# Four-layer kernel on one core: a new order for the opening transfers

## Chip, cores and metric

The kernel runs on one core of a Trainium2 chip. The metric is the device time of one execution in microseconds (us); it was 1640.69 us in the median of three runs (1639.33 to 1642.48).

PE is the matrix engine; DVE, ACT and POOL are the vector, scalar and GpSimd engines. SP issues most transfers, and ACT some: each of the two has a DMA queue of its own.

## What is computed

Input x is 128 batches of 32 channels by 512. Four layers, each a conditioning step and a feed-forward step, are added to x one after the other. The opening belongs to layer 0:

```python
out = lax.conv_general_dilated(x, weight, window_strides=(1,), padding=[(4, 4)],
        dimension_numbers=('NCH', 'OIH', 'NCH'), feature_group_count=4)      # 9 taps, 32 channels
out = out + ctx[:, :, None] + bias[None, :, None]       # ctx = cond_128 @ c_weight.T
x = x + gelu(out @ inter_w + inter_b) @ output_w + output_b                   # 512 -> 2048 -> 512
```

Three further layers (octonion ternary, LoRA routing, quantised) follow; the change leaves them alone.

## The kernel before

The 4096 rows (batch times channel) are 8 groups of four tiles of 128 rows. In layer 0, all matmuls are done with f16 high and low halves, so x, the weights and the intermediate values are each split by a cast (high) and a subtraction (low).

**Opening of group one.** SP loads the four tiles of x (L524) and three weight pieces of 512 KB (`piece`, L526 to L536; 16 pieces pass through five stage slots, even ones of inter_w, odd ones of output_w). DVE splits a tile (`first_split`, L1374 and L1376). SP stores each half, padded to 520 columns, to DRAM (L543) and reads it back in `shift_tile` (L511): four transfers per tile place high and low halves, shifted by 0 and by 1, into `x_shifted` for the convolution. `x_shifted` has two buffers, so the shift for tile m waits until convolution m-2 has read its buffer (`s_cmm`). SP works in order, so what follows a wait is queued behind it.

**Constants.** ACT issues loads for the context and taps (L669), both feed-forward biases (L670, L672). DVE builds the taps (L1388), PE transposes them and the context matrices (L1562 to L1570). The context plus a bias goes out to DRAM (`cond_bias`, L863) and comes back as rows on all partitions (`row_bias`, L868), for groups one and two, since the convolution's result has its rows on the free axis.

**Convolutions of group one.** PE does 80 matmuls of 64 columns for each of four tiles (`cond`, L1474). DVE adds bias and the low part (L1070, L1073), ACT casts (L676) and POOL subtracts (L938). Before the first sum DVE splits two weight pieces, and a third between sums two and three (`weight_low`, L1078; ACT's half is `weight_high`, L681).

**Loop.** For each group, 16 chunks f of 128 hidden features: hidden matmuls (L1440 to L1442), Gelu on ACT (L888), split on DVE and POOL (L1415, L1008), and output matmuls two chunks later. Chunks 6, 8, 10 and 12 hold the convolutions of the next group. In the first group ACT and DVE also split pieces 3 to 15. Chunk f waits for the pieces it reads (`s_wl`). The next group's x is cast at chunk 3, subtracted by POOL (L929), and stored and shifted by `shifted` (L513). Pieces 10 to 15 are issued by SP only after `shifted(1)`.

The layers behind it begin with weights prepared between chunks; their preparation waits for slots of the loop.

Of the kernel before, what the change touches and what calls it, by code (L numbers as in the profile page):

```python
# [7 lines left out]
P = 128  # L8
F32 = mybir.dt.float32
F16 = mybir.dt.float16  # L10
# [9 lines left out]
JB = P // C  # L20
# [95 lines left out]
def allocate(nc, hold):  # L116
# [34 lines left out]
    h.b2 = both.take("b2_rows", [P, D], F32)  # L151
    h.gate = both.take("oct_gate", [P, KD, F1], F16)
    h.up = both.take("oct_up", [P, KD, F1], F16)
    h.down = both.take("oct_down", [P, F1C, D], F16)
    h.tern = both.take("oct_scales", [P, 3], F32)
# [33 lines left out]
    h.ones = a0.take("ones", [P, P], F32)  # L189
    h.sums = a0.take("abs_sums", [P, 6], F32)  # L190
# [150 lines left out]
def layers(nc, a, h, out):  # L341

    with ExitStack() as ctx:
# [28 lines left out]
        s_xp0 = [sem(f"s_xp0{t}") for t in range(GT)]  # L372
        s_xin = [sem(f"s_xin{p}") for p in range(2)]
# [65 lines left out]

        def split_done(m):  # L440

            return L0G + m - GT * L1G // 2 - GT + 1 if m >= GT * L0G + GT else L0G
# [16 lines left out]
        def _(sp):  # L459
# [44 lines left out]
            def shift_tile(n, t):  # L504
                m = GT * n + t
                wait(sp, s_cmm, m - 1)
                for s in range(2):
                    v = h.xpad[s].rearrange("(m j c) d -> m c j d", j=JB, c=C)[m]
                    for k in range(SHIFTS):
                        at = (SHIFTS * s + k) * C  # L510
                        sp.dma_start(x3[at:at + C, m % 2, :, 0:XW - k], v[:, :, k:XW]).then_inc(s_x3[m % 2], 16)  # L511
# [153 lines left out]
        def _(act):  # L665
# [6 lines left out]
            act.dma_start(h.b2[:, :], a["L0_ffn_output_b"].partition_broadcast(P)).then_inc(s_b, 16)  # L672
# [193 lines left out]
            act.wait_ge(s_ctxout, 16)  # L866
            for g in range(2):
                act.dma_start(rowb[:, g, :], h.bias[0].rearrange("(g r) -> g r", r=GR)[g].partition_broadcast(P)  # L868
                              ).then_inc(s_rowb[g], 16)
            for c in range(KD):  # L870
                cond(0, c)
# [32 lines left out]
        def _(pool):  # L904
# [13 lines left out]
            nc.gpsimd.memset(x3[:, :, :, XW - 1:XW], 0.0)  # L918
            for t in xs:
                nc.gpsimd.memset(t[:, :, 0:PAD], 0.0)  # L920
                ins = nc.gpsimd.memset(t[:, :, PAD + D:XW], 0.0)
# [104 lines left out]
        def _(dve):  # L1026
# [18 lines left out]
            def mixed(m, layer, w):  # L1045
                g, t = divmod(w, GT)
                dve.wait_ge(s_cmm, m + 1)
                dve.wait_ge(s_cl, m - 1)
                if layer == 1:
                    dve.wait_ge(s_rowb[g % 2], 16 * ((L0G + g) // 2 + 1))  # L1050
                    bias = rowb[:, g % 2, t * P:(t + 1) * P]
                else:
                    dve.wait_ge(s_rowb2, 16 * (g + 1))
                    bias = h.rowb2[:, t * P:(t + 1) * P]
                nc.vector.tensor_tensor(by_chunk(c32[:, m % 2, :]), by_chunk(mix_bank),
                                        bias.unsqueeze(1).to_broadcast([P, KD, P]), ALU.add).then_inc(s_cread, 1)

            def cond(n, c):
# [7 lines left out]
                dve.wait_ge(s_rowb[n % 2], 16 * (n // 2 + 1))  # L1066
# [305 lines left out]
            def first_split(t):  # L1372
                dve.wait_ge(s_x0[t], 16)
                nc.vector.tensor_copy(xs[0][:, t, PAD:PAD + D], xb[0][:, t, :]).then_inc(s_xh0, 1)  # L1374
# [5 lines left out]
            first_split(0)  # L1380
            first_split(1)
# [15 lines left out]
            first_split(2)  # L1397
# [3 lines left out]
            first_split(3)  # L1401
# [28 lines left out]
        def _(pe):  # L1430
# [31 lines left out]
            def cond(n, c):  # L1462
# [5 lines left out]
                pe.wait_ge(s_x3[m % 2], 64 * (m // 2 + 1))  # L1468
                for k in range(KD):
                    for j in range(JB):  # L1470
                        at = k * 2 * P + j * 2 * C
                        for g in range(STEPS):
                            lo = k * P + SHIFTS * g
                            ins = nc.tensor.matmul(area[:, at:at + 2 * C], x3[:, m % 2, j, lo:lo + P],  # L1474
# [95 lines left out]
            matmul(out_bank[3][:, 0:C], h.embT[:, :], h.cwT[:, :]).then_inc(s_pre, 1)  # L1570
            pe.wait_ge(s_convl, 1)
            for c in range(KD):
                if c == 1:
                    pe.wait_ge(s_ctx, 1)
                wait(pe, s_cread, c - 1)
                cond(0, c)
# [205 lines left out]
```

## Time and profile before

| | before |
|---|---|
| median of 3 runs | 1640.69 us |
| profiled execution | 1637.64 us |
| its span | 1635.6 us |
| mean granted PE clock | 0.973 |
| PE busy | 1516.9 us (93%) |
| first hidden matmul of layer 0 | 43.25 us |

Times in the rows are counted from the span's start. A timeline row is start, duration, engine, line, operation, and in brackets the idle time before it and what ended it. "SPq" and "ACTq" rows are issues of transfers. A row with a count xN merges N neighbours; its duration reaches over all of them.

### The profile page before, as it was taken

How to read it: one execution, taken by the hardware profiler on the slowest of the kernel's cores; microseconds unless marked ns; L12 is line 12 of the kernel's file. 1: busy time of each engine (PE TensorE's matmuls, PEld its weight loads, DVE VectorE, ACT ScalarE, POOL GpSimd, SP SyncE). 2: the span in 40 equal slices, each digit the busy share in tenths (PEclk: the TensorE clock that was granted, in tenths of full speed). 3: DMA queues.
4: the chain of work that ended last, by engine and by line, in shares of the span. 5: the costliest groups of instructions: out<-in, count | busy, mean ns of one | idle time of the engine just before them, and what ended most of it. 6: DMA issues, size and time to landing. Idle time of an engine off the chain costs nothing.

```text
span 1635.6 us, 25610 instructions
## 1 busy us (share of the span) xinstructions
PE 1516.9 (93%) x10442; PEld 806.2 (49%) x10472; DVE 656.3 (40%) x1365; ACT 529.3 (32%) x906; POOL 731.7 (45%) x662
## 2 busy tenths in 40 slices
PE   3889999999999999999999999999999999988772
PEld 3445444545545454454454455555555455565531
DVE  3432213243322442511132337464655647474463
ACT  1323211131311111111142436353644546354432
POOL 1432323324243332424334456565666666565442
PEclk9999989999999999999999999999999999999885
DMA  9331303123040312207030001110101110000000
GB/s 255 90 103 61 92 26 110 46 76 79 1 132 15 98 40 67 79 17 207 1 106 7 10 2 31 39 30 15 49 15 42 29 41 16 14 23 14 15 26 13
DMA packets 107658, 87.34 MB, mean 53 GB/s; under 512 B 51072, under 2 KB 83440, under 8 KB 107543
## 3 DMA queue, kind: packets, MB, share of 16 engines
q1 hardware_dynamic: 100631, 82.74, 17.7%
q10 hardware_dynamic: 6912, 2.96, 0.7%
q8 instruction: 84, 1.38, 0.3%
q14 instruction: 31, 0.25, 0.0%
HBM read 57.34 MB, written 26.94 MB: 52 GB/s over the span
## 4 chain that ended last, share of the span: by engine, by line
PE 81%; DVE 5%; ACT 5%; DMA 3%; issue 2%; POOL 2%; SPq 1%; POOLq 0%; ACTq 0%; DVEq 0%
PE hidden_bank L1623 14%; PE outs_bank L1634 9%; PE outs_bank L1440 8%; PE outs_bank L1442 8%; PE outs_bank L1441 8%; PE hidden_bank L1440 6%; PE hidden_bank L1441 6%; PE hidden_bank L1442 6%; PE aux_bank L1474 4%; PE outs_bank L1705 2%; PE aux_bank L1440 1%; PE aux_bank L1442 1%; PE aux_bank L1441 1%; DMA x_shifted<-x_padded_low 1%; DMA x_padded_low<-x_low 1%
## 5 line engine op out<-in xcount | busy, mean ns | idle before, releaser
L1008 POOL TENSOR_TENSOR hidden_low<-hidden,hidden_high 128x512 f16<-128x512 f32 x128 | 156.2, 1220 | 488.9 <-DVE hidden_high L1415 488.9
L888 ACT ACTIVATE hidden<-hidden_bank,b 128x512 f32<-128x512 f32 x128 | 88.0, 687 | 581.6 <-PE hidden_bank L1442 580.8
L1440 PE MATMUL hidden_bank<-condT_high,w_high 128*128 128x512 f16 x512 | 197.8, 386 | 8.2 <-ACT hidden L888 4.8
L1441 PE MATMUL hidden_bank<-condT_low,w_high 128*128 128x512 f16 x512 | 197.7, 386 | 0.0
L1442 PE MATMUL hidden_bank<-condT_high,w_low 128*128 128x512 f16 x512 | 197.3, 385 | 0.0
L1415 DVE CAST hidden_high<-hidden 128x512 f16<-128x512 f32 x128 | 59.8, 467 | 339.9 <-ACT hidden L888 339.8
L1440 PE MATMUL outs_bank<-w_high,hidden_high 128*128 128x512 f16 x512 | 194.3, 380 | 0.0
L1441 PE MATMUL outs_bank<-w_low,hidden_high 128*128 128x512 f16 x512 | 194.2, 379 | 0.0
L1442 PE MATMUL outs_bank<-w_high,hidden_low 128*128 128x512 f16 x512 | 194.0, 379 | 0.0
L972 POOL TENSOR_TENSOR hidden_low<-hidden,hidden_high 128x512 f16<-128x512 f32 (+3 forms) x99 | 104.0, 1050 | 185.5 <-ACT hidden_high L840 185.4
L1623 PE MATMUL hidden_bank<-condT_high,oct_gate 128*128 128x512 f16 (+3 forms) x396 | 137.8, 357 | 9.9 <-ACT b_rows L827 8.9
L1623 PE MATMUL hidden_bank<-condT_low,oct_up 128*128 128x512 f16 (+3 forms) x396 | 138.8, 359 | 0.0
L1623 PE MATMUL hidden_bank<-condT_high,oct_up 128*128 128x512 f16 (+3 forms) x396 | 138.8, 359 | 0.0
L1623 PE MATMUL hidden_bank<-condT_low,oct_gate 128*128 128x512 f16 (+3 forms) x396 | 137.9, 357 | 0.0
L1634 PE MATMUL outs_bank<-oct_down,hidden_high 128*128 128x512 f16 (+1 forms) x352 | 133.5, 379 | 3.2 <-POOL hidden_low L972 3.2
L1634 PE MATMUL outs_bank<-oct_down,hidden_low 128*128 128x512 f16 (+1 forms) x352 | 133.4, 379 | 0.0
L1351 DVE SCALAR_TENSOR_TENSOR hidden<-hidden_bank,oct_scales,b_rows 128x512 f32<-128x512 f32 (+3 forms) x99 | 68.4, 691 | 119.6 <-PE hidden_bank L1623 96.9
L954 POOL TENSOR_TENSOR condT_low<-cond,condT_high 128x512 f16<-128x512 f32 x60 | 69.3, 1156 | 64.5 <-ACT condT_high L787 64.5
L1474 PE MATMUL aux_bank<-conv_steps,x_shifted 128*128 128x64 f16 x2400 | 77.7, 195 | 16.5 <-DMA x_shifted<-x_padded_low 16.5
L947 POOL TENSOR_TENSOR x_low<-x,x_high 128x512 f16<-128x512 f32 x60 | 69.5, 1158 | 50.4 <-ACT x_high L782 50.4
L1474 PEld LDWEIGHTS aux_bank<-conv_steps,x_shifted 128*128 128x128 f16 x2400 | 76.5, 100 | 23.8 <-issue 17.7
L1440 PEld LDWEIGHTS hidden_bank<-condT_high,w_high 128*128 128x128 f16 x512 | 51.1, 100 | 70.7 <-issue 8.3
(242 smaller groups left out, 2677.7 us busy)
## 6 DMA issues: line engine op xcount, KB each, us to landing
x_between<-x SPq DMA_DIRECT2D x8, 1024.0 KB, 4.3
x<-x_between SPq DMA_DIRECT2D x8, 1024.0 KB, 5.2
out<-x SPq DMA_DIRECT2D x32, 256.0 KB, 2.0
x<-in_x SPq DMA_DIRECT2D x7, 1024.0 KB, 5.4
row_bias<-cond_bias SPq DMA_DIRECT2D x22, 256.0 KB, 3.7
x_shifted<-x_padded_high SPq DMA_DIRECT2D x32, 130.0 KB, 2.5
x_shifted<-x_padded_low SPq DMA_DIRECT2D x32, 130.0 KB, 3.0
x_shifted<-x_padded_high SPq DMA_DIRECT2D x32, 129.8 KB, 2.9
```

The costliest lines, as they stand in the source:

```text
L888: nc.scalar.activation(h32[:, f % 2, :], hid_bank[f % 2][:, :], ACT.Gelu_apprx_tanh, bias=h.b1[:, f:f + 1], scale=1.0 / WS).then_inc(s_act ...
L947: nc.gpsimd.tensor_tensor(xs[1][:, m % GT, PAD:PAD + D], xb[BUFFER[g % GT]][:, t, :], xs[0][:, m % GT, PAD:PAD + D], ALU.subtract).then_in ...
L954: nc.gpsimd.tensor_tensor(low, by_chunk(c32[:, m % 2, :]), high, ALU.subtract).then_inc(s_cl, 1)
L972: nc.gpsimd.tensor_tensor(hid1[1][0:r, f, cols], h32[0:r, f % 2, cols], hid1[0][0:r, f, cols], ALU.subtract).then_inc(s_hl1, 1)
L1008: nc.gpsimd.tensor_tensor(hid[1][:, f % 3, :], h32[:, f % 2, :], hid[0][:, f % 3, :], ALU.subtract).then_inc(s_hl0, 1)
L1351: nc.vector.scalar_tensor_tensor(out=h32[0:r, f % 2, cols], in0=hid_bank[1][0:r, cols], scalar=h.tern[0:r, 1:2], in1=silu[0:r, cols], op0= ...
L1440: nc.tensor.matmul(out_ap, left[0], right[0], start=start and k == 0, stop=False)
L1441: nc.tensor.matmul(out_ap, left[0], right[1], start=False, stop=False)
L1442: ins = nc.tensor.matmul(out_ap, left[1], right[0], start=False, stop=stop and k == end)
L1474: ins = nc.tensor.matmul(area[:, at:at + 2 * C], x3[:, m % 2, j, lo:lo + P], h.conv[:, g, :, :].rearrange("p w o -> p (w o)"), start=g == ...
L1623: ins = nc.tensor.matmul(bank[0:r, cols], w[:, kc, f * P:f * P + r], cT[s][:, UNITS[u][0] % 2, kc, cols], start=kc + s == 0, stop=kc + s = ...
L1634: ins = nc.tensor.matmul(out_bank[o % 2], hid1[s][0:r, f, t * P:(t + 1) * P], h.down[0:r, f, :], start=f + s == 0, stop=f + s == F1C)
```

## The change

1. SP's order: all x tiles, then shifts of tiles 0 and 1, piece 0, shifts 2 and 3, piece 1, the output bias rows (b2, formerly on ACT), pieces 2 to 6.
2. The stores of padded halves of group one move from SP to ACT (`store_tile`). ACT also casts the high halves (`first_high`), and DVE subtracts (`first_low`), all four tiles before the taps.
3. Tiles 2 and 3 of group one get two buffers of their own (`x_shifted_first`, in room later used by the octonion weights). Their shifts wait for no convolution. Buffer counts are adjusted.
4. The bias rows of group one are made on chip: DVE multiplies the transposed context by the transposed weights, element by element (128 x 512), and copies one row of the side bias; PE sums over partitions with two f32 matmuls of ones into the first hidden bank; DVE copies the result. Only group two's rows go by way of DRAM.
5. ACT runs a one-column Gelu ahead of everything else it computes.
6. The splits of weight pieces 0, 1 and 2 are placed later among the first sums: piece 0 behind sum 1, pieces 1 and 2 behind sum 3.

```diff
+            if m in (2, 3):
+                return h.x3b[:, m - 2], s_x3b[m - 2], 64
...
-                wait(sp, s_cmm, m - 1)
+                if m >= GT:
+                    sp.wait_ge(s_cmm, m - 1 if m > GT + 1 else m - 3)
...
-            for p in range(3):
-                piece(p)
-            for t in range(GT):
-                sp.wait_ge(s_xs0, t + 1)
-                for s in range(2):
-                    sp.dma_start(rows(h.xpad[s], 0)[:, t, :], xs[s][:, t, :]).then_inc(s_xp0[t], 16)
-                if t == 1:
-                    sp.wait_ge(s_xp0[0], 32)
-                    shift_tile(0, 0)
-            sp.wait_ge(s_xp0[1], 32)
-            shift_tile(0, 1)
-            piece(3)
-            piece(4)
-            for t in (2, 3):
+            def shift_first(t):
                 sp.wait_ge(s_xp0[t], 32)
                 shift_tile(0, t)
-                piece(3 + t)
+
+            shift_first(0)
+            shift_first(1)
+            piece(0)
+            shift_first(2)
+            shift_first(3)
+            piece(1)
+            sp.dma_start(h.b2[:, :], a["L0_ffn_output_b"].partition_broadcast(P)).then_inc(s_b, 16)
+            for p in range(2, 7):
+                piece(p)
...
-            act.dma_start(h.b2[:, :], a["L0_ffn_output_b"].partition_broadcast(P)).then_inc(s_b, 16)
+            act.wait_ge(s_const, 1)
+            nc.scalar.activation(h.warm[:, :], h.ones[:, 0:1], ACT.Gelu_apprx_tanh)
...
+            def first_high(t):
+                act.wait_ge(s_x0[t], 16)
+                nc.scalar.copy(xs[0][:, t, PAD:PAD + D], xb[0][:, t, :]).then_inc(s_xh0, 1)
+
+            def store_tile(t):
+                act.wait_ge(s_xs0, t + 1)
+                for s in range(2):
+                    v = h.xpad[s].rearrange("(t p) d -> t p d", p=P)[t]
+                    act.dma_start(v, xs[s][:, t, :]).then_inc(s_xp0[t], 16)
+
+            act.wait_ge(s_zero, 1)
+            first_high(0)
+            for t in range(GT):
+                if t + 1 < GT:
+                    first_high(t + 1)
+                store_tile(t)
             act.wait_ge(s_pre, 2)
...
-            weight_high(0)
             act.wait_ge(s_ctx, 1)
             act.dma_start(h.bias[0].rearrange("(b o) -> b o", o=C), h.ctxb[:, :]).then_inc(s_ctxout, 16)
+            cond(0, 0)
+            act.wait_ge(s_ctxout, 16)
+            act.dma_start(rowb[:, 1, :], h.bias[0].rearrange("(g r) -> g r", r=GR)[1].partition_broadcast(P)
+                          ).then_inc(s_rowb[1], 16)
+            weight_high(0)
+            cond(0, 1)
+            cond(0, 2)
+            cond(0, 3)
             weight_high(1)
             weight_high(2)
...
+            nb = GR // C
+            nc.vector.tensor_copy(h32[0:1, 1, :].rearrange("p (b o) -> p b o", o=C),
+                                  h.fside[0:1, :].unsqueeze(1).to_broadcast([1, nb, C]))
+            nc.vector.tensor_tensor(h32[:, 0, :].rearrange("p (b o) -> p b o", o=C),
+                                    h.embT[:, 0:nb].unsqueeze(2).to_broadcast([P, nb, C]),
+                                    h.cwT[:, :].unsqueeze(1).to_broadcast([P, nb, C]), ALU.mult).then_inc(s_ctxin, 1)
...
-            weight_low(0)
-            weight_low(1)
+            dve.wait_ge(s_ctxmm, 1)
+            nc.vector.tensor_copy(rowb[:, 0, :], hid_bank[0][:, :]).then_inc(s_rowb_first, 1)
             cond(0, 0)
             cond(0, 1)
-            weight_low(2)
+            weight_low(0)
             cond(0, 2)
             cond(0, 3)
+            weight_low(1)
+            weight_low(2)
...
+            pe.wait_ge(s_ctxin, 1)
+            nc.tensor.matmul(hid_bank[0][:, :], h.ones[:, :], h32[:, 0, :], start=True, stop=False)
+            nc.tensor.matmul(hid_bank[0][:, :], h.ones[0:1, :], h32[0:1, 1, :], start=False, stop=True).then_inc(s_ctxmm, 1)
             pe.wait_ge(s_convl, 1)
```

## Rows read from the trace of the kernel before

**Rows 1.** Busy time, share of the span and instructions, from the page.
```profile
PE 1516.9 (93%) x10442; PEld 806.2 (49%) x10472; DVE 656.3 (40%) x1365; ACT 529.3 (32%) x906; POOL 731.7 (45%) x662
```
**Rows 2.** Chain that ended last, 0 to 100 us: start, duration, what.
```profile
0.80 3.11 DMA x<-in_x
...
6.24 8.12 DMA x_padded_low<-x_low
...
15.68 4.52 DMA x_shifted<-x_padded_low
...
94.93 5.73 DMA stage<-in_L_ffn_inter_w
```
**Rows 3.** Timeline of PE, the four first convolutions, and later f32 matmuls.
```profile
20.34 4.42 PE L1474 MATMUL aux_bank<-conv_steps,x_shifted 128*128 128x64 f16 x80 [8.79 <-DMA x_shifted<-x_padded_low]
25.45 2.69 PE L1474 MATMUL outs_bank<-conv_steps,x_shifted 128*128 128x64 f16 x80 [0.69 <-DMA x_shifted<-x_padded_low]
30.86 2.49 PE L1474 MATMUL aux_bank<-conv_steps,x_shifted 128*128 128x64 f16 x80 [2.72 <-DMA x_shifted<-x_padded_low]
35.83 4.04 PE L1474 MATMUL outs_bank<-conv_steps,x_shifted 128*128 128x64 f16 x80 [2.47 <-DMA x_shifted<-x_padded_low]
...
204.23 3.68 PE L1434 MATMUL aux_bank<-mix_weights,attT 8*128 8x512 f32 x4
```
**Rows 4.** Timeline of all engines, from the fourth convolution to the first hidden matmul.
```profile
39.90 0.69 DVE L1070 TENSOR_TENSOR cond<-outs_bank,row_bias 128x512 f32<-128x512 f32 x1 [5.09 <-PE outs_bank L1474]
...
41.35 0.62 ACT L676 CAST condT_high<-cond 128x512 f16<-128x512 f32 x1 [5.89 <-DVE cond L1073]
42.05 1.15 POOL L938 TENSOR_TENSOR condT_low<-cond,condT_high 128x512 f16<-128x512 f32 x1 [5.35 <-ACT condT_high L676]
...
43.25 0.61 PE L1440 MATMUL hidden_bank<-condT_high,w_high 128*128 128x512 f16 x1 [3.39 <-POOL condT_low L938]
```
**Rows 5.** Timeline of ACT: the b2 issue and the two table loads.
```profile
3.15 6.19 ACTq L672 DMA_DIRECT2D b_rows<-in_L_ffn_output_b  x1
9.38 1.28 ACT L859 ACT_TABLE_LOAD   x1 [9.38 <-issue]
...
47.64 1.28 ACT L888 ACT_TABLE_LOAD   x1 [5.67 <-PE hidden_bank L1442]
```
**Rows 6.** DMA issues in 0 to 60 us: count, size, median us to landing.
```profile
stage<-in_L_ffn_inter_w SPq DMA_DIRECT2D x5, 512.0 KB, 7.8
...
x<-in_x SPq DMA_DIRECT2D x1, 1024.0 KB, 9.3
...
x_padded_low<-x_low SPq DMA_DIRECT2D x4, 130.0 KB, 7.0
...
x_shifted<-x_padded_low SPq DMA_DIRECT2D x4, 129.8 KB, 5.0
```
**Rows 7.** DMA issues over the whole span, from the page.
```profile
out<-x SPq DMA_DIRECT2D x32, 256.0 KB, 2.0
...
x_shifted<-x_padded_low SPq DMA_DIRECT2D x32, 130.0 KB, 3.0
```
**Rows 8.** Timeline of PE at chunk 6 of the first group.
```profile
77.94 0.25 PE L1474 MATMUL aux_bank<-conv_steps,x_shifted 128*128 128x64 f16 x3 [1.89 <-DMA x_shifted<-x_padded_low]
```
**Rows 9.** Waits of PE, 43 to 260 us: total, times, longest.
```profile
PE hidden_bank L1440 <- ACT hidden L888: 4.8, 1, 4.8
```
**Rows 10.** Timelines of DVE and POOL, opening and first group.
```profile
4.47 0.69 DVE L1376 TENSOR_TENSOR x_low<-x,x_high 128x512 f16<-128x512 f32 x1
...
8.86 1.32 DVE L1388 TENSOR_TENSOR tapin<-tapw,tapmask 32x160 f32<-32x160 f32 x4 [2.63 <-DMA fside_rows<-in_fside_S]
...
61.21 6.65 POOL L929 TENSOR_TENSOR x_low<-x,x_high 128x512 f16<-128x512 f32 x4
```
**Rows 11.** Timeline of SP: two issues of shifts.
```profile
29.34 0.91 SPq L511 DMA_DIRECT2D x_shifted<-x_padded_low  x2
```
**Rows 12.** Stretch of the first hidden matmuls: length, busy of each engine, granted clock, DMA share.
```profile
43.20:46.40 3.20, 3.15 (x8) 1.19 (x9) 0.00 (x0) 0.00 (x0) 0.00 (x0) 0.50 0.00 0
```

More of the change, by code:

```diff
@@ L151, in allocate @@
     h.b2 = both.take("b2_rows", [P, D], F32)
+    opening = Room(nc, both.at)
+    h.x3b = opening.take("x_shifted_first", [P, 2, JB, XW], F16)
     h.gate = both.take("oct_gate", [P, KD, F1], F16)
@@ L154, in allocate @@
     h.down = both.take("oct_down", [P, F1C, D], F16)
+    assert opening.at <= both.at
     h.tern = both.take("oct_scales", [P, 3], F32)
@@ L189, in allocate @@
     h.ones = a0.take("ones", [P, P], F32)
+    h.warm = a0.take("warm", [P, 1], F32)
     h.sums = a0.take("abs_sums", [P, 6], F32)
@@ L372, in layers @@
         s_xp0 = [sem(f"s_xp0{t}") for t in range(GT)]
+        s_x3b = [sem(f"s_x3b{t}") for t in range(2)]
+        s_ctxin, s_ctxmm, s_rowb_first = sem("s_ctxin"), sem("s_ctxmm"), sem("s_rowb_first")
         s_xin = [sem(f"s_xin{p}") for p in range(2)]
@@ L438, in columns, with row_bias_in, shifted_rows @@
             return slice(P * UNITS[u][1], P * (UNITS[u][1] + UNITS[u][2]))
+        def row_bias_in(n):
+            return 16 * (n // 2 + n % 2)
+        def shifted_rows(m):
+            if m in (2, 3):
+                return h.x3b[:, m - 2], s_x3b[m - 2], 64
+            return x3[:, m % 2], s_x3[m % 2], 64 * (m // 2 + 1 if m < 2 else m // 2)
         def split_done(m):
@@ L505, in shift_tile @@
                 m = GT * n + t
-                wait(sp, s_cmm, m - 1)
+                if m >= GT:
+                    sp.wait_ge(s_cmm, m - 1 if m > GT + 1 else m - 3)
+                dst, done, _ = shifted_rows(m)
                 for s in range(2):
@@ L510, in shift_tile @@
                         at = (SHIFTS * s + k) * C
-                        sp.dma_start(x3[at:at + C, m % 2, :, 0:XW - k], v[:, :, k:XW]).then_inc(s_x3[m % 2], 16)
+                        sp.dma_start(dst[at:at + C, :, 0:XW - k], v[:, :, k:XW]).then_inc(done, 16)
             def shifted(n):
@@ L860, in _ @@
                 "p (g o) -> p g o", o=C)).then_inc(s_convh, 1)
-            weight_high(0)
             act.wait_ge(s_ctx, 1)
             act.dma_start(h.bias[0].rearrange("(b o) -> b o", o=C), h.ctxb[:, :]).then_inc(s_ctxout, 16)
+            cond(0, 0)
[6 more added lines that the diff above has]
+            cond(0, 3)
             weight_high(1)
             weight_high(2)
[L866 to L871, printed above, removed]
             def mlp_in(l, part):
@@ L918, in _ @@
             nc.gpsimd.memset(x3[:, :, :, XW - 1:XW], 0.0)
+            nc.gpsimd.memset(h.x3b[:, :, :, XW - 1:XW], 0.0)
             for t in xs:
@@ L1049, in mixed @@
                 if layer == 1:
-                    dve.wait_ge(s_rowb[g % 2], 16 * ((L0G + g) // 2 + 1))
+                    dve.wait_ge(s_rowb[g % 2], row_bias_in(L0G + g))
                     bias = rowb[:, g % 2, t * P:(t + 1) * P]
@@ L1065, in cond @@
                 wait(dve, s_cl, m - 1)
-                dve.wait_ge(s_rowb[n % 2], 16 * (n // 2 + 1))
+                if n == 0:
+                    dve.wait_ge(s_rowb_first, 1)
+                else:
+                    dve.wait_ge(s_rowb[n % 2], row_bias_in(n))
                 out = c32[:, s, :].rearrange("p (k j o) -> p k j o", k=KD, j=JB)
@@ L1370, in second, with first_low @@
                 late(SECOND + slot)
-            def first_split(t):
-                dve.wait_ge(s_x0[t], 16)
-                nc.vector.tensor_copy(xs[0][:, t, PAD:PAD + D], xb[0][:, t, :]).then_inc(s_xh0, 1)
+            def first_low(t):
                 dve.wait_ge(s_xh0, t + 1)
@@ L1379, in _ @@
             dve.wait_ge(s_zero, 1)
-            first_split(0)
-            first_split(1)
+            for t in range(GT):
+                first_low(t)
             dve.wait_ge(s_in, 64)
@@ L1396, in _ @@
             nc.vector.tensor_copy(h.cwT[:, :], out_bank[1][:, 0:C]).then_inc(s_emb, 1)
-            first_split(2)
+            dve.wait_ge(s_emb, 2)
+            nb = GR // C
[4 more added lines that the diff above has]
+                                    h.cwT[:, :].unsqueeze(1).to_broadcast([P, nb, C]), ALU.mult).then_inc(s_ctxin, 1)
             dve.wait_ge(s_convh, 1)
@@ L1467, in cond @@
                 area = conv_area(m)
-                pe.wait_ge(s_x3[m % 2], 64 * (m // 2 + 1))
+                rows, done, count = shifted_rows(m)
+                pe.wait_ge(done, count)
                 for k in range(KD):
@@ L1473, in cond @@
                             lo = k * P + SHIFTS * g
-                            ins = nc.tensor.matmul(area[:, at:at + 2 * C], x3[:, m % 2, j, lo:lo + P],
+                            ins = nc.tensor.matmul(area[:, at:at + 2 * C], rows[:, j, lo:lo + P],
                                                    h.conv[:, g, :, :].rearrange("p w o -> p (w o)"), start=g == 0,
@@ L1574, in _ @@
                     pe.wait_ge(s_ctx, 1)
+                    pe.wait_ge(s_rowb_first, 1)
                 wait(pe, s_cread, c - 1)
```

1 line of the change is left out of this document (removed).

## Prediction

> **What bounds the kernel now.** I read the busy table first: the tensor engine (PE) works 93% of the span [rows 1]. So only stretches where PE stands still, or runs slowly, can give time. The chain that ended last, read from its start, shows such a stretch at the beginning. The input lands at 3.91 us, the padded copy of the first tile takes 8.12 us to land, the shifted copy 4.52 us more [rows 2], and the first convolution starts at 20.34 us [rows 3]. Each of the four is 80 matmuls. They start at 20.34, 25.45, 30.86 and 35.83 us, so about 5 us apart although a fast one takes 2.49 us [rows 3]. Behind the fourth comes a fixed tail: two additions, a cast and a subtraction, and the first hidden matmul starts at 43.25 us [rows 4]. From there to 260 us PE waits for little: 4.8 us once [rows 9] and 1.89 us once [rows 8]. What matters is therefore how much earlier than 43.25 us the first hidden matmul can start, and whether a later wait takes the time back.
>
> Why is the copy slow? Around it lie 1.5 MB of weight pieces (three of 512 KB) issued before it and 256 KB of output bias. A 130 KB store of low halves lands in a median 7.0 us in the first 60 us, a shifted low copy in 5.0 us [rows 6]; over the whole run the latter takes 3.0 us, and a 256 KB output store 2.0 us [rows 7]. SP also waits in order: the two shifts for tiles 2 and 3 wait on a convolution, because only two buffers exist.
>
> **Part by part.** *1. ACT's opening.* The five small loads stay; the b2 load, which held ACT for 6.19 us, moves to SP. A Gelu table load of 1.28 us stands at 3.15 us in its place, where one stood at 9.38 us before; the second one at 47.64 us goes [rows 5]. The latter gives nothing: while ACT loads, PE has the next chunk of 12 matmuls to do. Gelu and casts then run from one table, as the casts behind 47.64 us needed no further load. So ACT is free at about 4.7 us (3.15 + 1.28 + an estimated 0.2 for one column). The Trainium skill, "ScalarE: Activation LUTs", What ACT_TABLE_LOAD costs, gives about 2.66 us with the drain for a switch. By it, ACT would be free 1.4 us later and the gain would be 11.8 us instead of 13.2; here the load row has 1.28 us and the activation begins 1.30 us after the load's start, so the trace speaks against it.
>
> *2. Splitting and storing.* ACT casts (0.62 us each [rows 4]) and DVE subtracts (0.69 us [rows 10]). Cast 0 ends at 5.3, subtraction 0 at 6.05. ACT then issues two stores at about 0.45 us each (two shift issues of SP take 0.91 us [rows 11]). Its order is cast 0, cast 1, stores 0, cast 2, stores 1, cast 3, stores 2, stores 3. The first stores go at 6.05 and 6.5 us, the second at 7.6, the third at 9.15, the fourth at 10.05; cast 3 ends at 9.15 and subtraction 3 at 9.85. Landing without the weights: lower bound 2.0 us (the 256 KB output store [rows 7]), upper bound 8.12 us [rows 2]. I take 2.9 us, near the uncontended rows, since only 0.8 MB of input is ahead. Tile 0 is in memory at 9.4 us, against 14.36.
>
> *3. Shifts.* Four issues, the last beginning about 1.3 us after the first, landing 3.0 us [rows 7] to 5.0 us [rows 6], taken as 3.5: tile 0 is ready at 9.4 + 1.3 + 3.5 = 14.2 us. Shift 1 is issued 11.1 to 12.8, piece 0 at 12.8, shift 2 from 13.3 to 15.0, shift 3 from 15.0 to 16.7. Nothing waits for a convolution any more. Even at a landing of 5.9 us, which is a little above the 5.0 us of the crowded opening, tile 2 is ready at 20.5 and tile 3 at 22.2. The Trainium skill, "DMA: Bandwidth & Descriptors", Issuing engines are not separate DMA queues, says that issuing from two engines saves only the issue time because all share the same DMA engines. By it the second queue would be worth only the first pair of issues, under 1 us, and the rest must come from the order; my sum agrees with that split.
>
> *4. Constants and the bias rows.* DVE now does all four subtractions before the tap products. These take 1.32 us [rows 10]: 9.85 to 11.2. Copying two transposes, 0.45 us, leads to 11.65. The added work is a copy of one row and a 128x512 product: I take 0.5 + 0.7 us (a 128x512 operation on DVE is 0.69 us), so 12.85 us. Then PE does two f32 matmuls of 512 columns. Four f32 matmuls of 512 columns take 3.68 us [rows 3], thus 0.88 us apiece. The first convolution of before ran its 80 matmuls in 4.42 us, against 2.49 at full rate, so a young PE is near half rate; two matmuls then take 1.75 to 3.5 us. I take 3.5, nearest to the opening row: 16.35 us. They stand ahead of convolution 0 on PE, so 16.35, not 14.2, is its start. That is 4.0 us before the old 20.34. DVE's 0.69 us copy to SBUF ends at 17.05, before the first addition.
>
> *5. The convolutions.* Number 0 follows directly on busy matmuls: 2.7 us as the second of before (2.69), bounds 2.49 and 4.42. It ends at 19.05. Then 2.5 us each without waits: ends 21.6, 24.1 and 26.6. Checks: convolution 2 needs the sums of number 0 (two DVE operations, 1.4 us, done 20.5), number 3 those of number 1 (23.0). DVE's weight_low(0) stands before sum 2; it needs ACT's 1.05 us weight_high(0), hence piece 0, landed at 12.8 + 7.8 [rows 6] = 20.6. ACT is at it from 21.5 to 22.6, DVE from 23.0 to 24.2, sum 2 ends at 25.7: nobody waits. The tail from the fourth convolution to hidden was 43.25 - 39.87 = 3.38 us; so hidden starts at 30.0 us. **Gain 13.2 us.** The first matmuls of before were at the granted level 0.50, that is 1.2 GHz, until 46.4 us, behind 3.4 us of standing still [rows 12]. The stand before hidden is as long now, so this cost stays.
>
> *6. The rest.* weight_low(1) and (2) move behind sum 3: ACT's part runs to about 30.8 and DVE's to 32.2 us. Hidden chunk 2 asks for them after 24 matmuls, 8 of them at 0.43 us and the others at 0.22 as before: 30.0 + 7 = 37 us, cover 5 us. The b2 issue on SP costs 0.45 us, up to 6.19 if it is held as on ACT [rows 5]; then pieces 2 to 4 are issued at 24 instead of 18 and land near 32. The cover bears it. The next group's input (1 MB) is issued near 31.4, landing 9.3 us [rows 6], at 41; its cast came at 59.0 us, ahead of POOL's subtraction at 61.21 [rows 10], thus 15.8 us behind hidden's start: 45.8 us. Behind that stand POOL's 6.65 us and a round trip that already ends 1.89 us late [rows 8]: if the 4.8 us of cover went, each further microsecond would cost one. The 4.8 us wait in chunk 10 stays: piece 10 goes out only after the shifts that wait for a convolution in chunk 8, lands 5.73 us later [rows 2], and is split. Both ends move together. Relaxing the wait of tile 4's shift gains nothing, as its data come later than the semaphore. Extra memset and 0.2 us of other small work are hidden.
>
> Sum: the profiled execution takes 1637.64 us, 2.04 around its span of 1635.6, and becomes 1624.4. The median of before lies 3.05 above that execution, hence 1640.7 - 13.2 = **1627.5 us**.
>
> **Rivals.** *A, transfers stay slow.* All 16 DMA engines are shared, so stores, shifts and piece 0 still collide. With 7.0 us for the store and 5.0 for a shift, tile 0 is ready at 6.5 + 7.0 + 1.3 + 5.0 = 19.8 and hidden starts at 19.8 + 2.7 + 7.5 + 3.4 = 33.4 or later: gain 9.8 at most, 1631 us. For it: medians of the crowded opening. Against: the weights that crowded it now come later.
> *B, the opening of before was only cover.* The time returns later: the weight ring or the second group's input becomes late, as in step 6, by the full gain. About 1639 us. For it: pieces 5 to 7 lose about 12 us of lead. Against: covers of 4.8 and 5 us.
> *C, slower.* The b2 issue and the queue behind it delay piece 2. ACT takes weight_high(2) ahead of the first Gelu, and PE's chunk 2 waits for that Gelu. It decides only once piece 2 lands beyond 35 us, and is a loss against before beyond about 49 us. With b2 taking 12 us for the issue and 18 for piece 2 that would be 17.5 + 12 + 18 = 47.5; it would have to be somewhat worse again, for 1645 us. The rows give 6.19 and 7.8, so it is unlikely.
> *D, more.* PE's f32 matmuls at 0.88 us and convolution 0 at 2.49 remove 2 us: gain 15.2, 1625.5.
>
> **Chances.** Forecast with D (gain 10.5 to 15.5, a little beyond) 0.66, A 0.22, B 0.08, C 0.04. The range takes in D with 2 us of scatter at its low end, and most of A at its high end: 1623.5 to 1633. A measurement of this kernel can tell about 0.2%, 3.3 us. Faster by more holds the forecast, A and a third of B: 0.91; within it 0.05; slower 0.04.
>
> **What would show it.** PE's timeline: the two f32 matmuls near 13 us, convolution 0 near 16, the four without gaps, hidden at 30. The landing of x_padded_low at about 3 us. SP's timeline: shifts 2 and 3 ahead of 17 us. PE's waits: still 4.8 and about 1.9 us. Wrong would be a gap between the convolutions (late shifts or weight_low(0)), a new wait in chunks 2 to 6, or a granted clock lower than before behind the opening.

## The result and the profile after

The changed kernel takes 1627.49 us in the median of six runs (1623.36 to 1635.07), against 1638.92 us for the kernel before, which was timed again beside it (six runs, 1637.84 to 1642.48). The ratio is 0.9936 with a 95% interval of 0.9918 to 0.9955, so it is faster by 11.4 us between the medians, with an interval of about 7.4 to 13.4 us. The profiled execution was the fastest of the six, 1623.36 us with a span of 1621.1. Its distance from the profiled execution of before, 14.3 us, is therefore more than the change is worth in the median.

PE's timeline of the changed kernel, from the new f32 matmuls to the first hidden matmul, answers to [rows 3, 4]. A row is start, duration, engine, line, operation, and in brackets the idle time before it:

```profile
12.02 2.08 PE L1614 MATMUL hidden_bank<-hidden,ones 128*128 128x512 f32 x2
14.02 2.07 PE L1615 MATMUL hidden_bank<-hidden,ones 1*128 1x512 f32 x2
...
16.02 4.45 PE L1516 MATMUL aux_bank<-conv_steps,x_shifted 128*128 128x64 f16 x80
...
20.28 2.90 PE L1516 MATMUL outs_bank<-conv_steps,x_shifted 128*128 128x64 f16 x80
...
23.02 1.56 PE L1516 MATMUL aux_bank<-conv_steps,x_shifted_first 128*128 128x64 f16 x48
...
27.05 1.10 PE L1516 MATMUL aux_bank<-conv_steps,x_shifted_first 128*128 128x64 f16 x32 [2.47 <-issue]
...
27.98 4.04 PE L1516 MATMUL outs_bank<-conv_steps,x_shifted_first 128*128 128x64 f16 x80
...
35.41 0.61 PE L1481 MATMUL hidden_bank<-condT_high,w_high 128*128 128x512 f16 x1 [3.39 <-POOL condT_low L971]
```

The first convolution starts at 16.02 us instead of 20.34, and the waits for shifted tiles are gone. But the third convolution is in two pieces, 48 matmuls and 32, with 2.47 us between them that no engine and no transfer is named for. Behind it the fourth takes 4.04 us. Hidden starts at 35.41 us, 7.84 us before the old 43.25, not 13.2.

Transfers of 0 to 60 us (count, size, median us to landing), to be set beside [rows 6]:

```profile
stage<-in_L_ffn_inter_w SPq DMA_DIRECT2D x5, 512.0 KB, 7.2
...
x_padded_low<-x_low ACTq DMA_DIRECT2D x4, 130.0 KB, 2.9
...
x_shifted<-x_padded_low SPq DMA_DIRECT2D x2, 130.0 KB, 4.0
...
x_shifted_first<-x_padded_low SPq DMA_DIRECT2D x2, 129.8 KB, 7.2
```

The store lands in 2.9 us instead of 7.0, the size that was forecast. The shifts of tiles 2 and 3, issued around and behind piece 0, take 7.2. They were early enough all the same.

ACT's timeline, beside [rows 5]: the one load at the front, and the one-column Gelu 1.30 us behind the load's start.

```profile
3.15 1.28 ACT L687 ACT_TABLE_LOAD   x1 [3.15 <-issue]
4.45 0.20 ACT L687 ACTIVATE warm<-ones 128x1 f32<-128x1 f32 x1
```

PE at chunk 10 of the first group, before and after, answers to [rows 9]. The two rows below it, of SP's timeline, show the end of that group, again before and after.

```profile
103.15 0.61 PE L1440 MATMUL hidden_bank<-condT_high,w_high 128*128 128x512 f16 x1 [4.84 <-ACT hidden L888]
...
94.39 0.39 PE L1481 MATMUL hidden_bank<-condT_high,w_high 128*128 128x512 f16 x1 [3.18 <-ACT hidden L920]
```

```profile
148.64 0.39 SPq L586 DMA_DIRECT2D x_between<-x  x1
...
137.58 0.40 SPq L600 DMA_DIRECT2D x_between<-x  x1
```

Before, this wait was 4.84 us, matmuls behind it ran at 0.43 us instead of 0.22 until 108 us (granted clock 0.51 from 101 to 108 us), and the group ended at 148.64. The changed kernel waits 3.18 us in this execution and runs at full rate behind it. So the first group ends 11.06 us earlier: 7.84 of them are the opening, the rest comes from here. Whether that second part belongs to the change is not shown: in eight other profiled executions with the same queue order the first group took anything from 102.5 to 108.0 us behind hidden. One wait grew: in chunk 6 PE waits 2.80 us for a shifted tile, against 1.89 in [rows 8].

### The profile page after: what moved, and what is told of

The parts are those of the page before. It is cut to its first block, busy times and chain, and to the rows that moved or that the text cites. A ratio compares the mean times of both kernels' runs of the same rounds, so it can differ in the third digit from the quotient of the medians.

```text
span 1621.1 us, 25650 instructions
## 1 busy us (share of the span) xinstructions
PE 1517.6 (94%) x10476; PEld 804.1 (50%) x10476; DVE 656.5 (40%) x1364; ACT 530.8 (33%) x910; POOL 730.7 (45%) x663
## 4 chain that ended last, share of the span: by engine, by line
PE 81%; DVE 5%; ACT 5%; POOL 3%; issue 2%; DMA 2%; SPq 1%; ACTq 0%; POOLq 0%; DVEq 0%
PE hidden_bank L1669 14%; PE outs_bank L1680 9%; PE outs_bank L1481 8%; PE outs_bank L1483 8%; PE outs_bank L1482 8%; PE hidden_bank L1481 6%; PE hidden_bank L1483 6%; PE hidden_bank L1482 6%; PE aux_bank L1516 4%; PE outs_bank L1751 2%; PE aux_bank L1481 1%; PE aux_bank L1483 1%; PE aux_bank L1482 1%; POOL x_low L962 1%; DVE abs_max L1322 1%
## 5 line engine op out<-in xcount | busy, mean ns | idle before, releaser
L855 ACT CAST hidden_high<-hidden 128x512 f16<-128x512 f32 (+3 forms) x99 | 56.2, 568 | 90.4 <-DVE hidden L1387 90.4
L842 ACT ACTIVATE b_rows<-hidden_bank,oct_scales 128x512 f32<-128x512 f32 (+3 forms) x99 | 63.2, 638 | 56.3 <-PE hidden_bank L1669 56.1
```

## Experiments

Each is a version of the changed kernel. Hidden start and group end are read from its profiled execution; ratios are against the kernel before, run on the same chip.

### The old order of weights

```diff
+            for p in range(3):
+                piece(p)
+
             def shift_first(t):
...
             shift_first(0)
             shift_first(1)
-            piece(0)
             shift_first(2)
             shift_first(3)
-            piece(1)
```

> The changed kernel, but weight pieces 0 to 2 are issued right behind the x tiles, as before the change; everything else (stores on ACT, own buffers, bias rows on chip) stays. Theory (the order is what pays: the stores and shifts queue behind 1.5 MB of weights): the padded tile lands in 6 to 8 us instead of 2.9, the first convolution starts 4 to 6 us later than 16.0, hidden starts near 40 instead of 35.4, and 4 us of the gain go. Rival (the bias rows or buffers pay): the first convolution still starts near 16 and hidden near 35 to 36.

The store of low halves lands in 5.6 us in the median instead of 2.9, and the first shift goes out at 15.15 us instead of 8.81. PE's timeline:

```profile
20.52 4.43 PE L1517 MATMUL aux_bank<-conv_steps,x_shifted 128*128 128x64 f16 x80 [1.68 <-DMA x_shifted<-x_padded_low]
...
31.50 1.09 PE L1517 MATMUL aux_bank<-conv_steps,x_shifted_first 128*128 128x64 f16 x32 [2.38 <-issue]
...
39.87 0.61 PE L1482 MATMUL hidden_bank<-condT_high,w_high 128*128 128x512 f16 x1 [3.40 <-POOL condT_low L972]
```

The mechanism is as forecast: weights ahead of the stores cost 4.5 us until hidden. A part of it is the issue itself: ACT's first store took 3.27 us to issue instead of 0.53, so the splits behind it and the taps came later too. Only 3.4 us of the gain are left there. The total does not show the loss: 1628.59 us, ratio 0.9938 (0.9920 to 0.9957), with its profiled execution near the slow end at 1637.7. The intervals are about 6 us wide, so totals of this size can't decide such a term; the timeline does.

### Bias rows by way of DRAM

```diff
-            nc.tensor.matmul(hid_bank[0][:, :], h.ones[:, :], h32[:, 0, :], start=True, stop=False)
-            nc.tensor.matmul(hid_bank[0][:, :], h.ones[0:1, :], h32[0:1, 1, :], start=False, stop=True).then_inc(s_ctxmm, 1)
...
+            for g in range(2):
+                act.dma_start(rowb[:, g, :], h.bias[0].rearrange("(g r) -> g r", r=GR)[g].partition_broadcast(P)
+                              ).then_inc(s_rowb[g], 16)
```

> The changed kernel, but the bias rows of group one go out to DRAM and come back, as before; no f32 matmuls of ones. Theory A (the f32 matmuls on PE, 4.1 us long, only stand in the way; the rows would have been there in time): the first convolution starts at 14 to 15 instead of 16.0, and hidden 1 us earlier. Theory B (the rows would be late): ctx is ready at 12.3, out 4.6 us and back 6 to 7 us, thus rows at 23.5 to 25, behind the end of the first convolution; DVE's first sum starts at 24 instead of 20.5, and hidden comes 0 to 3 us later.

Both halves of the trade show. The first convolution starts at 15.12 us, 0.9 earlier. The rows, 8.7 us to landing, come too late, and PE waits for the sum:

```profile
26.73 3.75 PE L1505 MATMUL aux_bank<-conv_steps,x_shifted_first 128*128 128x64 f16 x80 [4.92 <-DVE cond L1107]
```

Hidden starts at 36.20 us, 0.8 later than with rows made on chip. Total 1631.53 us, ratio 0.9960 (0.9943 to 0.9977). Theory B held. This part is worth about 1 us in the opening; the on-chip sum costs PE nearly what it saves. The third convolution is whole here, so PE's wait for the sum also hid the nameless stand of 2.47 us.

### Two buffers

```diff
-            if m in (2, 3):
-                return h.x3b[:, m - 2], s_x3b[m - 2], 64
...
-                if m >= GT:
-                    sp.wait_ge(s_cmm, m - 1 if m > GT + 1 else m - 3)
+                wait(sp, s_cmm, m - 1)
```

> The changed kernel, but tiles 2 and 3 use the two old buffers, so their shifts wait for convolutions 0 and 1 (which end at 20.5 and 23.2). Expected by all: shift 2 issued at 20.5, ready at 26 to 27 instead of before 23; shift 3 issued behind it, ready near 29 to 30; hidden 2 to 4 us later than 35.4. If the stand of 2.47 us inside convolution 2 is a fetch of PE's instructions, it should fall at the same matmul (the 48th of the third 80) or be swallowed by the wait for the shift.

```profile
27.62 4.43 PE L1513 MATMUL aux_bank<-conv_steps,x_shifted 128*128 128x64 f16 x80 [5.06 <-DMA x_shifted<-x_padded_low]
31.86 3.21 PE L1513 MATMUL outs_bank<-conv_steps,x_shifted 128*128 128x64 f16 x80
```

PE waits 5.06 us for the shift of tile 2 and hidden starts at 38.47 us, 3.1 later. Total 1633.45 us, ratio 0.9962 (0.9944 to 0.9980). The third convolution is whole here: the nameless stand is hidden in the wait. So the 3.1 us are a net value, the cost of the wait less the stand that it hid.

### Weights held back

```diff
             shift_first(3)
+            sp.wait_ge(s_cmm, 3)
             piece(1)
```

> The changed kernel, but SP waits until the third convolution is done before it issues piece 1, b2 and the pieces behind. Theory (PE stands 2.47 us inside convolution 2 because a block of its instructions comes late over DMA engines that are full of weights): the stand goes or falls under 1 us, the fourth convolution runs at full rate, hidden starts at 31 to 33 instead of 35.4. Rival (the block takes that long with idle engines too): the stand stays near 2.5 us and hidden at 35.4. In both cases pieces 1 to 4 land 7 us later, so that chunk 2 may wait up to 3 us, and the total may give back what the opening gains.

```profile
22.83 1.56 PE L1517 MATMUL aux_bank<-conv_steps,x_shifted_first 128*128 128x64 f16 x48
25.56 1.09 PE L1517 MATMUL aux_bank<-conv_steps,x_shifted_first 128*128 128x64 f16 x32 [1.17 <-issue]
26.49 2.50 PE L1517 MATMUL outs_bank<-conv_steps,x_shifted_first 128*128 128x64 f16 x80
...
32.37 0.39 PE L1482 MATMUL hidden_bank<-condT_high,w_high 128*128 128x512 f16 x1 [3.39 <-POOL condT_low L972]
```

The stand falls from 2.47 to 1.17 us, the fourth convolution runs in 2.50 instead of 4.04, and hidden starts 3.0 us earlier, though this execution was 0.7 us late at the first convolution. No chunk up to 9 waits for weights. Total 1625.01 us, ratio 0.9913 (0.9886 to 0.9939). The stand did not go quite below 1 us as forecast. Of the 3.0 us, 0.9 come from the first two convolutions, whose pace also differs between executions of the changed kernel (below), so they are not shown to be the work of the hold.

### A busy PE, and where the stand sits

```diff
+            pe.wait_ge(s_const, 6)
+            for _ in range(26):
+                nc.tensor.matmul(hid_bank[1][:, 0:P], h.identb[:, :], h.identb[:, :], start=True, stop=True)
             pe.wait_ge(s_tapin, 1)
```

> The changed kernel, with 26 more matmuls of 128 columns (f16-sized operands, identity by identity, into a bank that is overwritten later) on PE behind the first two transposes, in the 3 us in which PE otherwise waits for the taps. Two questions. Clock: if PE is slow in convolution 0 because it did too little before, convolution 0 takes 2.5 to 3.5 us instead of 4.45 and hidden comes 1 to 2 us earlier; if that work makes no difference, it stays 4.4. Instruction blocks: theory (the stand inside convolution 2 is the border of a fixed block of PE's instructions) puts it 26 matmuls earlier, behind the 22nd of the third 80; the rival (a transfer or semaphore of that moment) leaves it behind the 48th.

```profile
12.57 1.12 PE L1617 MATMUL hidden_bank<-hidden,ones 128*128 128x512 f32 x2 [0.32 <-DVE hidden L1435]
...
15.29 3.96 PE L1516 MATMUL aux_bank<-conv_steps,x_shifted 128*128 128x64 f16 x80 [0.54 <-DMA x_shifted<-x_padded_low]
...
21.99 0.80 PE L1516 MATMUL aux_bank<-conv_steps,x_shifted_first 128*128 128x64 f16 x22 [0.41 <-DMA x_shifted_first<-x_padded_low]
25.04 3.00 PE L1516 MATMUL aux_bank<-conv_steps,x_shifted_first 128*128 128x64 f16 x58 [2.24 <-issue]
27.84 2.63 PE L1516 MATMUL outs_bank<-conv_steps,x_shifted_first 128*128 128x64 f16 x70
31.45 0.47 PE L1516 MATMUL outs_bank<-conv_steps,x_shifted_first 128*128 128x64 f16 x10 [0.97 <-issue]
```

With 26 matmuls more in front, the stand comes behind the 22nd matmul instead of the 48th, exactly 26 earlier, and a second stand appears 128 matmuls behind the first (58 + 70). Each matmul has its weight load, so 128 matmuls are 256 instructions. The stand is tied to a count of PE's instructions, not to a transfer or a semaphore. This confirms the theory that the place goes by the count. The second stand is only 0.97 us long, with the weights in flight.

On the clock the answer is mixed. Each f32 matmul takes 1.12 us instead of 2.08, thus PE was near its higher level (2.4 GHz) when they came. But the granted clock was 0.51 over 15.1 to 18.5 us, near the lower level (1.2 GHz), although PE had been busy but for short gaps and was busy for 3.21 of these 3.40 us. So the first convolution still took 3.96 us. Hidden came at 35.30 us, 0.1 earlier, and the total is 1630.38 us, ratio 0.9947 (0.9926 to 0.9968). Making PE busy early bought nothing that lasted.

### Stores on SP

```diff
+            for t in range(GT):
+                sp.wait_ge(s_xs0, t + 1)
+                for s in range(2):
+                    v = h.xpad[s].rearrange("(t p) d -> t p d", p=P)[t]
+                    sp.dma_start(v, xs[s][:, t, :]).then_inc(s_xp0[t], 16)
             shift_first(0)
```

> The changed kernel, but SP issues the eight stores, all ahead of its first shift; ACT only casts. Theory (the second queue as such pays little): ACT's casts are no longer spread out by issues, so the taps come earlier (DVE done with the four tiles near 8.5 instead of 9.4) but shift 0 starts at 10 to 11 instead of 8.8. Tile 0 is ready near 16, convolution 0 starts at 16 to 17 instead of 16.0, and the total is within 1.5 us of the changed kernel. Rival (the second queue is what pays): convolution 0 starts 3 us later or more.

```profile
15.09 4.44 PE L1520 MATMUL aux_bank<-conv_steps,x_shifted 128*128 128x64 f16 x80
```

Without the issues between its casts, ACT feeds DVE sooner, the taps are ready sooner, and the first convolution starts at 15.09, earlier than in the changed kernel and than the 16 to 17 expected. Hidden starts at 34.82, 0.6 earlier. Total 1630.02 us, 2.5 above the changed kernel's median where 1.5 was expected, but its ratio of 0.9944 (0.9924 to 0.9964) overlaps that of the changed kernel. The second queue is not what pays. This agrees with the Trainium skill, "DMA: Bandwidth & Descriptors", Issuing engines are not separate DMA queues, by which only the issue time can be saved.

### Piece 10 ahead of the waiting shift

```diff
                 for t in range(GT):
+                    if n == 1 and t == 2:
+                        piece(10)
                     shift_tile(n, t)
```

> The changed kernel, but SP issues piece 10 ahead of the second group's shift for tile 2, which waits for a convolution; nothing else moves. Theory (chunk 10 waits because piece 10 is queued on SP behind that wait): the 3.2 us wait of PE in chunk 10 goes, and with it any half-rate matmuls behind it; the total falls by 3 to 5 us. Rival (DVE's or ACT's splitting is the limit there): the wait stays over 2 us.

PE's waits from 15 to 250 us (total, times, longest) show no wait in chunk 10 any more:

```profile
PE hidden_bank L1483 <- POOL condT_low L973: 3.4, 1, 3.4
PE aux_bank L1518 <- DMA x_shifted<-x_padded_low: 3.2, 1, 3.2
PE aux_bank L1518 <- issue: 3.0, 1, 3.0
```

Total 1622.90 us, ratio 0.9913 (0.9886 to 0.9941), 4.6 us below the changed kernel's median; the two ratios are 3.8 us apart and their intervals overlap, so the timeline decides. Hidden to group end takes 97.8 us, and the granted clock is 1.00 from 60 to 100 us. The wait is a matter of SP's order, as [rows 2] and step 6 of the prediction read it.

### Held weights and piece 10 together

```diff
             shift_first(3)
+            sp.wait_ge(s_cmm, 3)
...
+                    if n == 1 and t == 2:
+                        piece(10)
```

> The changed kernel with both: weights from piece 1 on held until convolution 2 is done, and piece 10 ahead of the waiting shift. If both terms add: hidden at 32 to 33, no wait in chunk 10, total 3 to 5 us below the kernel with the hold alone (1625.0), thus 1620 to 1622. If they overlap (the held weights shift the ring): total within 2 us of 1625.

Together they give 1618.88 us (1617.24 to 1619.09), ratio 0.9877 (0.9854 to 0.9900). In the profiled execution hidden starts at 33.21 (32 to 33 expected) behind a stand of 1.76 us, and no wait in chunk 10 is left. Within the noise the terms add: SP's timeline has the end of the first group at 131.96 us, 5.6 us ahead of the changed kernel's profiled execution.

```profile
131.96 0.40 SPq L603 DMA_DIRECT2D x_between<-x  x1
```

### One f32 matmul

```diff
-            nc.vector.tensor_copy(rowb[:, 0, :], hid_bank[0][:, :]).then_inc(s_rowb_first, 1)
+            nc.vector.tensor_tensor(rowb[:, 0, :].rearrange("p (b o) -> p b o", o=C),
+                                    hid_bank[0][:, :].rearrange("p (b o) -> p b o", o=C),
+                                    h.fside[:, :].unsqueeze(1).to_broadcast([P, nb, C]), ALU.add).then_inc(s_rowb_first, 1)
...
-            nc.tensor.matmul(hid_bank[0][:, :], h.ones[0:1, :], h32[0:1, 1, :], start=False, stop=True).then_inc(s_ctxmm, 1)
```

> The changed kernel, but the side bias is added by DVE while it copies the sums to SBUF, so PE does one f32 matmul instead of two and DVE copies no bias row (0.41 us). Theory (the f32 matmuls set the start of convolution 0): it starts 1 to 2.4 us earlier, at 14 to 15, until the shift of tile 0 sets it. What follows moves with it, but the stand at the instruction border too, for that comes a fixed time behind the border before it: hidden at 33.5 to 34.5 instead of 35.4. Rival (data are what convolution 0 waits for): start stays within 0.5 us of 16.0.

```profile
11.80 2.05 PE L1614 MATMUL hidden_bank<-hidden,ones 128*128 128x512 f32 x2
15.08 4.42 PE L1516 MATMUL aux_bank<-conv_steps,x_shifted 128*128 128x64 f16 x80 [1.23 <-DMA x_shifted<-x_padded_low]
...
22.13 1.62 PE L1516 MATMUL aux_bank<-conv_steps,x_shifted_first 128*128 128x64 f16 x50
26.53 1.22 PE L1516 MATMUL aux_bank<-conv_steps,x_shifted_first 128*128 128x64 f16 x30 [2.77 <-issue]
```

The start moves by 0.94 us, until tile 0's data bind it (1.23 us of waiting). The stand moves to the 50th matmul: two matmuls fewer in front, two later. Hidden starts at 34.83, later than the 33.5 to 34.5 expected: the stand does not come a fixed time behind the border before it. The total is not better: 1630.24 us, ratio 0.9955 (0.9941 to 0.9968). In its profiled execution hidden to group end took 108.0 us against 102.2, with granted clocks of 0.83, 0.77 and 0.88 in three 10 us stretches between 70 and 110 us.

### All three

```diff
+            sp.wait_ge(s_cmm, 3)
...
+                        piece(10)
...
-            nc.tensor.matmul(hid_bank[0][:, :], h.ones[0:1, :], h32[0:1, 1, :], start=False, stop=True).then_inc(s_ctxmm, 1)
```

> The changed kernel with all three edits: weights from piece 1 held until convolution 2 is done, piece 10 ahead of the waiting shift, one f32 matmul. If the terms add: hidden near 31, total 1 to 2 us below the 1618.9 of the kernel with the first two, thus 1617 to 1618. If the opening has become bound by tile data and instruction blocks: the same 1619.

```profile
15.55 3.98 PE L1519 MATMUL aux_bank<-conv_steps,x_shifted 128*128 128x64 f16 x80 [0.89 <-DMA x_shifted<-x_padded_low]
...
23.74 1.62 PE L1519 MATMUL aux_bank<-conv_steps,x_shifted_first 128*128 128x64 f16 x50 [1.87 <-DMA x_shifted_first<-x_padded_low]
25.84 1.03 PE L1519 MATMUL aux_bank<-conv_steps,x_shifted_first 128*128 128x64 f16 x30 [0.49 <-issue]
```

1618.96 us (1616.72 to 1624.25), ratio 0.9887 (0.9868 to 0.9906): the same as without the third edit. PE now waits 0.89 us for tile 0 and 1.87 us for tile 2, and stands 0.49 us at the border: the opening has become bound by tile data. Hidden starts at 32.60, not near 31.

### The changed kernel once more

No edit.

> The changed kernel once more, unaltered, beside the two above. The profiled execution of it was the fastest of six (1623.36, median 1627.49). Expected: median 1626 to 1629; in the profile again a stand of 2 to 3 us behind the 48th matmul of convolution 2, convolution 0 at 4.2 to 4.5 us, hidden at 35 to 36, and a wait in chunk 10 of 3 to 5 us whose size, with the clock behind it, carries the spread between executions.

```profile
22.22 1.56 PE L1516 MATMUL aux_bank<-conv_steps,x_shifted_first 128*128 128x64 f16 x48
27.47 1.86 PE L1516 MATMUL aux_bank<-conv_steps,x_shifted_first 128*128 128x64 f16 x32 [3.69 <-issue]
...
95.89 0.38 PE L1481 MATMUL hidden_bank<-condT_high,w_high 128*128 128x512 f16 x1 [3.62 <-DVE w_low L1114]
```

1628.55 us, ratio 0.9941 (0.9924 to 0.9959). The stand is at the same matmul and 1.2 us longer; the first convolution took 3.73 us, less than expected, and hidden started at 36.57, beyond the 35 to 36 expected. The wait in chunk 10 was 3.62 us. The two kernels with piece 10 moved and weights held had runs within 1.9 us in one case and 7.5 in the other, so I do not say that chunk 10 carries the spread between executions. The spread goes with the granted clock of the whole execution: the six executions of the changed kernel beside the result run from a span of 1621.1 us at a mean of 0.978 to 1632.7 at 0.968, in that order. What makes the clock differ stays open.

## Why the prediction was right, and where its steps were not

The sign and the size came out, but that the time agrees to 0.01 us (1627.5 forecast, 1627.49 measured) is luck. The opening gave 7.8 us, not 13.2. The forecast started from a median of 1640.69 us, and the kernel before, timed again, had 1638.92. The measured gain of 11.4 us has an interval of about 7.4 to 13.4, which holds both 7.8 and 13.2, so the total can't tell them apart; the timelines do.

- **Steps 1 and 2 held, step 3 in part.** ACT's load and activation ended at 4.65 us, the stores landed in 2.9, tile 0's fourth shift began at about 10.2 us, and none of the four convolutions waited for tile data. The experiment with the old order shows the cause: 5.6 us landing and a first shift 6.3 us later. But the shifts of tiles 2 and 3 landed in up to 7.2 us, where step 3 took 3.5 and allowed 5.9. Tile 2 was ready near 22.0 us (its last issue near 14.8, plus 7.2), behind the 21.6 at which the forecast started convolution 2. The slower convolutions hid this; in the kernel with all three edits PE waited 1.87 us for tile 2.
- **Step 4: the start held, a term did not.** The f32 matmuls took 4.1 us, above the upper bound of 3.5: each of the two calls shows as two records of 1.04 us, so the four records of [rows 3] were two calls, not four, and I had sized a call at half (3.68 us for four records is also 0.92 apiece, not 0.88). DVE came 0.8 us sooner, which made up for it. The convolution started at 16.02, forecast 16.35. That they stood in front of it was right; without the second, 0.94 us came back before data bound.
- **Step 5 failed: "Number 0 follows directly on busy matmuls: 2.7 us", "Then 2.5 us each without waits".** From start to start number 0 took 4.26 us, 1.6 too many (3.73 to 4.45 us busy in the runs with the same f32 matmuls in front): 4 us of f32 matmuls did not bring PE to full rate, and without them (bias rows by way of DRAM, behind 3.03 us of standing still) number 0 took much the same, 4.36. The granted clock reads 1.00 there, from 16.0 to 20.4 us, so only the pace of the matmuls shows it; why PE ran at that pace stays open. Number 1 took 2.74, 0.2 too many. In number 2 PE stood for 2.47 us at an instruction border, so 4.96 us, 2.5 too many. Number 3 ran near half rate behind that (granted clock 0.57 between 28 and 32 us), 4.05 us, 1.5 too many. Together 5.8 us, less 0.3 for the earlier start: 5.5, and the timeline has 35.41 against 30.0.
- **The stand had no term in the sum and no rival.** Before the change there were no f32 matmuls of ones. By the count of the run with one of them, where the border came two matmuls later, it then lay behind the 52nd matmul of the third convolution. PE met it near 32.5 us, some 6.9 us behind the border before it (the 4th of the second, near 25.6), because it kept waiting for shifts. The change took those waits away and uncovered it. In the runs with this instruction count PE resumed 5.2 to 7.8 us behind the start of the second convolution (20.40 to 25.56 with weights held, 19.71 to 27.47 at most); at full rate 128 matmuls take 4.0. The packets of the instruction queue in the traces say the same. In the changed kernel the first lands at 25.60 us and PE resumes 1.45 us later; in all eleven stands PE resumes 1.3 to 1.6 us behind the landing of such a packet. Before the change that packet had landed at 27.94 us, well ahead of 32.5.
- **Step 6 held for the weights, not for the wait.** No chunk from 2 to 9 waited for a piece. b2 took 0.47 us to issue, not up to 6.19. The 4.8 us wait in chunk 10 stayed in every kernel with the old SP order (3.2 to 5.1 us) but was smaller than before in the profiled execution, with full rate behind it; the wait of 1.9 us in chunk 6 grew to 2.8. From hidden to group end it took 105.4 us before, 102.2 after and 102.5 in the second profile of the changed kernel, but 103.2 to 108.0 in the other variants that left piece 10 where it was. So the 3.2 us that the forecast lacks here lie within what single executions differ by, and that 7.8 + 3.2 = 11.0 us comes close to the 11.4 between the medians proves nothing. The profiled execution gained 3.4 us more behind the first group. It also had the highest granted clock of the six, 0.978, against 0.973 in the profile of before.
- **Rivals.** A, slow transfers, was not it for the stores and tile 0 (2.9 us, no wait): the shortfall was on PE. But the shifts of tiles 2 and 3 were as slow as A says and stood next in line. B and C did not happen: nothing was late for want of lead. D fell with step 5.

What pays, by hidden start: the order 4.5 us, own buffers 3.1, rows on chip 0.8, the second queue nothing (hidden came 0.6 us sooner without it). The values for buffers and rows are net of the stand that the wait hid. The move of the b2 load, the table load at the front and the place of the splits have no run of their own. Totals are too scattered to rank these; those of the buffers and the chip rows lie 4 to 6 us above the changed kernel's.

## What to carry to other kernels

When a change takes waits away from an engine that issues hundreds of small instructions, ask how long it took from one block of instructions to the next: a wait may have been the cover of their fetch. Keep large transfers that nobody needs yet out of the queue until the urgent chain is through; holding them back moved hidden 3.0 us here, while taking one f32 matmul out of the chain moved it 0.6. In a queue that works in order, put what the critical loop needs ahead of any issue that waits on that loop.

## What the runs showed of the hardware

- PE stands at fixed counts of its own instructions: behind the 48th, 50th or 22nd matmul of the third convolution as two were taken off or 26 added in front, and again 256 instructions later. The stand was 2.2 to 3.7 us with the transfers of weights running (the second one of the run with 26 more matmuls 1.0) and 0.5 to 1.8 with them held. The transfer view has, in the stretch from 24 to 26 us of the changed kernel, one packet of the instruction queue (packets, MB, share) among 576 others at full load:

```profile
q1 hardware_dynamic: 576, 0.71, 102.8%
q8 instruction: 1, 0.02, 3.4%
```

  The Trainium skill, "Runtime: NRT & Kernel Launch", Instruction fetch mechanics, says that instructions come in blocks of 256 while the current block runs, and that crossing a border is mostly hidden. The count agrees; that it is hidden does not hold here, where matmuls come every 31 ns and the transfers keep the DMA engines full. That the load lengthens the fetch rests on three profiled executions with weights held against seven without. It is not the packet that gets longer (1.1 to 1.4 us in either case) but the time until it starts: 2.4 to 3.6 us behind the border before with weights held, 3.9 to 5.1 without. The load alone does not explain it, for before the change the packet started about 1.0 us behind its border, with a DMA share of 1.07 from 25.5 to 26.5 us. What delays its start stays open.
- Four microseconds of f32 matmuls left the first f16 convolution slow (3.7 to 4.45 us for 80 matmuls, 2.50 at full rate), while 26 short matmuls in front brought each f32 matmul from 2.08 to 1.12 us and the convolution to 3.96, within that range.
- A stand of 2.47 us was enough for the next convolution to run at a granted 0.57 (behind stands of 1.17 and 1.76 us it took 2.50 us, full rate), whereas a wait of 3.2 to 3.6 us in chunk 10 was followed by full rate in two executions. Length of the stand alone does not tell what PE's clock does next.
